# Attention scores on two row halves of the TensorE array, with regrouped row maxima

## The diff under test

The stacks of odd heads move to partitions 64 to 96 of the query and key stacks; even heads stay at 0 to 32. Each product of an even head is followed by that of an odd head, which writes another PSUM bank. The maxima of a batch are made in eight groups of four heads over two banks (1,024 elements a partition for the second token tile, 512 for the first) in place of twelve groups in one bank each. Batch 0 alternates banks 2-3 and 4-5; later batches use 4-5 alone, so a group waits for the reduction of the one before it. Units 2 and 5 have two groups, one ahead of the weigh and one behind; the other units have one. The stacks and the maximum rows go by twice as many DMAs of half the size. Ahead of the loop, the keys of batch 1 move behind batch 0's first two groups of maxima, one of four warming products goes, the warming products between groups are smaller, and batch 0's first two units get two warming products each.

```diff
-WARM_MAXIMA = 4
+WARM_MAXIMA = 3
+ODD = P // 2
-MAXU = 3 * H // 4
+MAXU = H // 2
+EARLY_MAXIMA, LATE_MAXIMA = {2: 0, 5: 4}, {2: 1, 3: 2, 4: 3, 5: 5, 6: 6, 7: 7}
...
-        qs = sb("qs", [SROWS, STACKS, H, T], F16)
-        ks = sb("ks", [SROWS, STACKS, H, T], F16)
+        qs = sb("qs", [ODD + SROWS, STACKS, H // 2, T], F16)
+        ks = sb("ks", [ODD + SROWS, STACKS, H // 2, T], F16)
-        EX = [PS[:, 2 * n:2 * n + 2, :].rearrange("p a b -> p (a b)") for n in range(2)]
+        EX = [PS[:, 2 * n:2 * n + 2, 0:T + P] for n in range(2)]
+        def max_banks(b, v):
+            first = 2 if b == 0 and v % 2 == 0 else 4
+            return PS[:, first:first + 2, :]
...
-                eng.dma_start((qs, ks)[n][DH * c:DH * c + DH, b % STACKS, :, :], parts[:, b % 2, n, part, :]).then_inc(
-                    stack_in[b % 2], 16)
+                for side in range(2):
+                    at = ODD * side + DH * c
+                    eng.dma_start((qs, ks)[n][at:at + DH, b % STACKS, :, :], parts[side::2, b % 2, n, part, :]).then_inc(
+                        stack_in[b % 2], 16)
...
         def scores(pe, b, par, u):
...
+            if b == 0 and u == 1:
+                pe.wait_ge(max_ok, MAXU - 1)
+            for first, keys_of in ((0, slice(0, P)), (P, slice(P, T))):
+                for side in range(2):
+                    of = slice(ODD * side, ODD * side + SROWS)
+                    at = slice(0, T) if first == 0 else slice(T, T + P)
+                    ins = pe.matmul(EX[u % 2][:, side, at], ks[of, b % STACKS, u, keys_of], qs[of, b % STACKS, u, first:T],
+                                    start=True, stop=True)
...
         def maxima(pe, b, par, v):
...
-            wait(pe, max_ok, n - 1)
-            bank = PS[:, 4 + v % 2, :]
-            g, r = v // 3, v % 3
+            wait(pe, max_ok, n - 1 if b == 0 else n)
+            g, tile = v // 2, 1 - v % 2
+            first, n = (P, T) if tile else (0, P)
+            for m in range(2):
+                for side in range(2):
+                    of = slice(ODD * side, ODD * side + 4 * DH)
+                    pe.matmul(max_banks(b, v)[:, side, n * m:n * m + n], qs[of, b % STACKS, 2 * g + m, first:first + P],
+                              ks[of, b % STACKS, 2 * g + m, 0:n], start=(m == 0), stop=False, skip_group_check=True)
+            for side in range(2):
+                ins = pe.matmul(max_banks(b, v)[:, side, 0:2 * n].rearrange("p (m k) -> p m k", m=2)[:, :, n - P:n],
+                                identb[:], causal[:], start=False, stop=True, skip_group_check=True)
...
-            keys(pe, 1)
             keep_warm(WARM_MAXIMA, 3)
             for i, par in steps(-1, B):
...
+                    if falls(i, u, -1, 2):
+                        pe.wait_ge(latT_sb, 2)
+                    if u in EARLY_MAXIMA and has(i + 1):
+                        maxima(pe, i + 1, 1 - par, EARLY_MAXIMA[u])
+                        if not has(i):
+                            keep_warm(1, 6, P)
                     if u >= 2 and has(i):
                         weigh(pe, i, par, u - 2)
...
-                    if u >= 2 and has(i + 1):
-                        for v in (2 * (u - 2), 2 * (u - 2) + 1):
-                            maxima(pe, i + 1, 1 - par, v)
-                            if not has(i):
-                                keep_warm(1, 3, T)
+                    if u in LATE_MAXIMA and has(i + 1):
+                        maxima(pe, i + 1, 1 - par, LATE_MAXIMA[u])
+                        if not has(i):
+                            keep_warm(1, 6, P)
+                    if falls(i, u, -1, 2):
+                        keys(pe, 1)
+                    if i == 0 and u < 2:
+                        keep_warm(2, 6)
...
         def row_max(dve, b, par, v):
...
+            g, tile = v // 2, 1 - v % 2
+            n = T if tile else P
+            dve.tensor_reduce(mx[:, par, tile, 4 * g:4 * g + 4].rearrange("p (m j) -> p m j", j=2),
+                              max_banks(b, v)[:, :, 0:2 * n].rearrange("p j (m k) -> p m j k", m=2),
+                              AX_X, ALU.max).then_inc(max_ok, 1)
...
+                    if falls(i, u, -1, 3):
+                        rotate(dve, 1, k_bank(1), k_pe, k_tmp, k_sum)
+                    if falls(i, u, -1, 4):
+                        low_half(dve, 1, 1, k_hi, k_ok)
...
                     if u >= 2 and has(i + 1):
-                        row_max(dve, i + 1, 1 - par, 2 * (u - 2))
-                        row_max(dve, i + 1, 1 - par, 2 * (u - 2) + 1)
+                        if u in EARLY_MAXIMA:
+                            row_max(dve, i + 1, 1 - par, EARLY_MAXIMA[u])
+                        row_max(dve, i + 1, 1 - par, LATE_MAXIMA[u])
```

More of the change, by code:

```diff
@@ L109, in build @@
         identb = sb("identb", [P, P], BF16)
-        ones16 = sb("ones16", [P, STACKS * H * T // P], F16)
-        causal = sb("causal", [P, 4, P], BF16)
+        ones16 = sb("ones16", [P, STACKS * H // 2 * T // P], F16)
+        causal = sb("causal", [P, 2, P], BF16)
         ast = sb("ast", [P, TT, 6])
@@ L357, in m_row @@
             wait(eng, sc_pe, UNITS * (b - STACKS + 1))
-            eng.dma_start(qs[4 * DH:SROWS, b % STACKS, 8 * half:8 * half + 8, :], mneg[:, half, :]).then_inc(
-                m_in[half], 16)
+            for side in range(2):
+                eng.dma_start(qs[ODD * side + 4 * DH:ODD * side + SROWS, b % STACKS, 4 * half:4 * half + 4, :],
+                              mneg[side::2, half, :]).then_inc(m_in[half], 16)
         def pad(eng, half):
@@ L374, in _ @@
             sp.wait_ge(ones_ok, 1)
-            sp.dma_start(ks[4 * DH:SROWS, :, :, :], ones16[:]).then_inc(ones_in, 16)
+            for side in range(2):
+                sp.dma_start(ks[ODD * side + 4 * DH:ODD * side + SROWS, :, :, :], ones16[:]).then_inc(ones_in, 16)
             sp.wait_ge(soft_ok, 1)
@@ L415, in negate @@
             act.wait_ge(m_pe, 2 * b + half + 1)
-            wait(act, m_in[half], 16 * b)
+            wait(act, m_in[half], 32 * b)
             act.activation(mneg[:, half, :], MISC[0:H // 2, 0:T], ACT.Copy, scale=-1.0).then_inc(m_neg, 1)
@@ L420, in high_half @@
             act.wait_ge(total, b + 1)
-            wait(act, stack_in[b % 2], 128 * (b // 2))
+            wait(act, stack_in[b % 2], 256 * (b // 2))
             act.activation(parts[:, b % 2, n, 0, :], qk[:], ACT.Copy).then_inc(high, 1)
@@ L508, in _ @@
             normed(act, 1)
-            high_half(act, 1, 1, k_sum, k_hi)
             for i, par in steps(-1, B):
@@ L515, in _ @@
                         wait(act, av_pe, n - RING + 1)
-                        act.activation(probs[:, u % RING, :], EX[u % 2][:, 0:CHUNK],
+                        act.activation(probs[:, u % RING, :].rearrange("p (j c) -> p j c", j=2), EX[u % 2],
                                        ACT.Exp, scale=SCALE).then_inc(exp_ok, 1)
@@ L548, in _ @@
                         high_half(act, i + 2, 0, q_sum, q_hi)
+                    if falls(i, u, -1, 3):
+                        high_half(act, 1, 1, k_sum, k_hi)
                     if u == 4 and has(i) and has(i + 2):
@@ L632, in mask @@
             pool.wait_ge(exp_ok, n + 1)
-            settle(pool, n)
-            for blocks in (p[:, 0:2 * T].rearrange("p (h q) -> p h q", h=2)[:, :, 0:P],
-                           p[:, 2 * T:CHUNK].rearrange("p (h q) -> p h q", h=2)):
+            heads = p.rearrange("p (j c) -> p j c", j=2)
+            for blocks in (heads[:, :, 0:P], heads[:, :, T:T + P]):
                 pool.affine_select(out=blocks, in_=blocks, compare_op=ALU.is_ge, fill=0.0, base=0,
@@ L646, in _ @@
             pool.affine_select(out=causal[:], in_=causal[:], compare_op=ALU.is_ge, fill=-1.0e30, base=0,
-                               pattern=[[0, 4], [-1, P]], channel_multiplier=1).then_inc(ids, 1)
+                               pattern=[[0, 2], [-1, P]], channel_multiplier=1).then_inc(ids, 1)
             pool.memset(ones16[:], 1.0).then_inc(ones_ok, 1)
@@ L772, in scores @@
             if u == 0:
-                pe.wait_ge(m_in[0], 16 * (b + 1))
+                pe.wait_ge(m_in[0], 32 * (b + 1))
             if u == 4:
-                pe.wait_ge(m_in[1], 16 * (b + 1))
+                pe.wait_ge(m_in[1], 32 * (b + 1))
             wait(pe, exp_ok, n - 1)
[L777 to L782, removed]
+            if b == 0 and u == 1:
[6 more added lines that the diff above has]
+                                    start=True, stop=True)
             ins.then_inc(sc_pe, 1)
@@ L794, in weigh @@
                 out = weighted(b)[:, h // 8]
-                pe.matmul(out, vst[:, par, 0, h, :], probs[:, u % RING, T * j:T * j + T], start=(h % 8 == 0),
+                pe.matmul(out, vst[:, par, 0, h, :], probs[:, u % RING, (T + P) * j:(T + P) * j + T], start=(h % 8 == 0),
                           stop=False, skip_group_check=True)
```

(24 more changed lines are left out.)

## The computation

```python
q = (x @ Wq.T).reshape(b, t, N_HEADS, HEAD_DIM).transpose(0, 2, 1, 3)      # 16 heads of 8
latent = layernorm(x @ Wdkv.T, ln_g, ln_b)                                  # 64 features
k = (latent @ Wuk.T).reshape(b, t, N_HEADS, HEAD_DIM).transpose(0, 2, 1, 3)
v = (latent @ Wuv.T).reshape(b, t, N_HEADS, HEAD_DIM).transpose(0, 2, 1, 3)
q, k = apply_rope(q), apply_rope(k)
scores = jnp.einsum('bhqd,bhkd->bhqk', q, k) / np.sqrt(HEAD_DIM)
scores = jnp.where(causal, scores, -jnp.inf)
attn = jax.nn.softmax(scores, axis=-1)
out = jnp.einsum('bhqk,bhkd->bhqd', attn, v).transpose(0, 2, 1, 3).reshape(b, t, D_MODEL)
x = x + out @ Wo.T
x = x + moe(rmsnorm(x, norm2_w), gate_w, gate_b, W1, b1, W2, b2)            # argmax of 4 experts
```

## Baseline

| what | value |
|---|---|
| device time, median of 3 runs | 366.85 us (363.78 to 371.4) |
| the profiled execution | 368.28 us, span 366.6 us, granted TensorE clock 0.923 |
| busy over the span | PE 87%, PEld 61%, DVE 58%, POOL 45%, ACT 34% |
| 105 to 175 us, busy of 70 us | PE 69.2 us, DVE 44.0 us, ACT 31.2 us, POOL 28.3 us |
| row maxima on DVE | L1184 x64, 685 ns each; L1187 x32, 691 ns each (512 elements a partition) |
| row maxima in 105 to 175 us | 32 of them, with 12 a batch: a batch takes about 26 us |
| scores of one unit (L778, L781) | first at 151.45 us, the work behind them at 151.88 us |
| "weigh" of one unit (L795, L797) | 152.84 to 154.25 us |
| DVE in units 1 and 2 of a batch | busy from 147.97 us to the reductions at 151.13 us |

### Profiler output for the unedited kernel

The page is one execution under the profiler, slowest core; times in us unless marked ns, Lnnn a source line. Parts: engine busy times, 40 slices in busy tenths (PEclk is TensorE's granted clock), DMA queues, the critical chain, the costliest instruction groups (busy, mean ns, idle before and its releaser), DMA issues. The chain is left out here.

```text
span 366.6 us, 6545 instructions
## 1 busy us (share of the span) xinstructions
PE 318.5 (87%) x1937; PEld 223.9 (61%) x1938; DVE 212.3 (58%) x597; ACT 122.9 (34%) x290; POOL 163.3 (45%) x342
## 2 busy tenths in 40 slices
PE   1778777798999999999999989999999975688893
PEld 1423374355666767777667757767767852487883
DVE  4868246364344783883785695684754664255551
ACT  1022122213223535444434534434425421233330
POOL 8598142104213516426514714615427364156664
PEclk9989956598599999999989999999999996899999
DMA  8900211610011011012011011011000013232210
GB/s 279 351 1 1 73 31 29 68 18 4 0 30 30 0 30 29 2 29 58 5 29 31 31 29 30 31 30 32 29 2 30 2 44 100 58 96 85 86 53 18
DMA packets 18509, 17.52 MB, mean 48 GB/s; under 512 B 2080, under 2 KB 16416, under 8 KB 18352
## 3 DMA queue, kind: packets, MB, share of 16 engines
q1 hardware_dynamic: 14576, 8.84, 12.0%
q10 hardware_dynamic: 2528, 5.16, 4.2%
q0 software_dynamic: 1376, 3.16, 2.6%
HBM read 8.77 MB, written 4.29 MB: 36 GB/s over the span
## 5 line engine op out<-in xcount | busy, mean ns | idle before, releaser
L636 POOL TENSOR_SCALAR_AFFINE_SELECT arena<-arena 128x256 f32<-128x256 f32 x128 | 50.4, 419 | 124.9 <-ACT arena L516 124.7
L795 PE MATMUL PS<-arena,vst 128*128 128x256 f32 x256 | 82.8, 406 | 1.0 <-POOL arena L636 1.0
L516 ACT ACTIVATE arena<-PS 128x768 f32<-128x768 f32 x64 | 51.9, 811 | 86.8 <-PE PS L781 86.3
L797 PEld LDWEIGHTS PS<-arena,vst 128*128 128x128 f32 x256 | 50.4, 197 | 7.4
L1184 DVE TENSOR_REDUCE mx<-PS 128x2 f32<-128x512 f32 x64 | 42.8, 685 | 20.5 <-PE PS L816 20.3
L797 PE MATMUL PS<-arena,vst 128*128 128x128 f32 x256 | 50.7, 281 | 0.0
L795 PEld LDWEIGHTS PS<-arena,vst 128*128 128x128 f32 x256 | 40.3, 196 | 7.4 <-issue 2.0
L1169 DVE RECIPROCAL iv<-avs 64x128 f32<-64x128 f32 x32 | 30.1, 945 | 16.1 <-ACT avs L535 14.3
L1096 PE MATMUL PS<-second,vst 128*128 x152 | 32.2, 300 | 0.7 <-ACT vst L582 0.7
L1187 DVE TENSOR_REDUCE mx<-PS 128x4 f32<-128x512 f32 x32 | 22.1, 691 | 16.6 <-PE PS L823 16.4
L929 PE MATMUL PS<-fx,w 128*128 128x512 f32 (+1 forms) x64 | 28.8, 576 | 0.0
(11 more groups left out here) (204 smaller groups left out, 550.0 us busy)
## 6 DMA issues: line engine op xcount, KB each, us to landing
vst<-sorted_rows SPq DMA_DIRECT2D x19, 128.5 KB, 2.0
qs<-parts SPq DMA_DIRECT2D x32, 64.0 KB
ks<-parts SPq DMA_DIRECT2D x30, 64.0 KB
w<-pack ACTq DMA_DIRECT2D x1, 1040.5 KB, 9.5
X<-x SPq DMA_DIRECT2D x4, 256.0 KB, 8.4
second<-pack ACTq DMA_DIRECT2D x4, 256.0 KB, 10.3
w<-pack ACTq DMA_DIRECT2D x1, 674.0 KB, 7.4
sorted_rows<-blank SPq DMA_DIRECT2D x5, 128.5 KB, 5.2
```

The lines of the kernel that those rows point to most:

```text
L516: act.activation(probs[:, u % RING, :], EX[u % 2][:, 0:CHUNK], ACT.Exp, scale=SCALE).then_inc(exp_ok, 1)
L636: pool.affine_select(out=blocks, in_=blocks, compare_op=ALU.is_ge, fill=0.0, base=0, pattern=[[0, 2], [1, P]], channel_multiplier=-1).then ...
L795: pe.matmul(out, vst[:, par, 0, h, :], probs[:, u % RING, T * j:T * j + T], start=(h % 8 == 0), stop=False, skip_group_check=True)
L797: ins = pe.matmul(out[:, P:T], vst[:, par, 1, h, :], probs[:, u % RING, 2 * T + P * j:2 * T + P * j + P], start=False, stop=(h % 8 == 7), ...
```

## Forecast, written ahead of the run

TensorE's gapless in-order stream was taken as the bound, as long as VectorE keeps up. From 366.85 us, 13 for the loop, 6 ahead of batch 0 and 1 for the clock came off: about 347 us, range 336 to 359.

## Measured

Change in run time: +5.2%.

The changed kernel takes 385.43 us (median of 4, 384.84 to 386.72) against 367.87 us (median of 4, 363.78 to 371.4): ratio 1.052, 95% interval 1.042 to 1.062, so it is slower by 5%. The forecast was 347 us. Executions of one kernel differ by up to some 3%, and the ratios and intervals in this document take only those within 1.5% of the fastest, so they differ a little from the quotient of the medians.

What follows compares the result with a forecast made beforehand.

Steps and rivals of the forecast that it cites:

- What is saved on TensorE's stream: Batch loop: score products for maxima 1.9 us, scores 1.4 us less, mask products 0.4 us back; 2.9 us a batch saved.
- The stretch ahead of batch 0: Before the loop: keys moved behind, one warming product fewer, eight groups for twelve; first scores about 6 us earlier.
- The 1 us for the clock in batch 0: Clock of 0.64 from 95 to 105 us costs about 3.5 us; extra warming products may give 1 us net.
- The waits given back: Later groups wait for the previous group's reduction: 1.2 us a batch lost, leaving 1.7, or 13 us over eight batches.
- the guess of one to two us: Unit 2: VectorE is backlogged until about 151.1 us, so TensorE would stand for one to two us.
- The clock in the loop: Batch loop: the sum has no term for a slower clock behind the new waits.
- The way to the other side: Row halves don't run side by side: loop saves nothing, 13 us lost, time near 373 us; slower given 0.06.

## Review

### Why the prediction was wrong

The main cause: TensorE stands for VectorE's reductions, and its clock falls behind the pauses. In units 2 and 5 the second group of maxima waits for the reduction of the first, which uses the same two banks. In VectorE's program order that reduction comes late: in unit 2 behind softmax work, in unit 5 behind the second residual, which itself waits for products ("finish") that TensorE issues only after the first group and the weigh, the product with the values. The waits are 29.0 us in the loop over the batches, and 44.4 us of that loop ran at half clock (1.2 GHz), against 17.1 us before. The changed kernel took 385.4 us, and the forecast was 347 us (336 to 359). With the early reductions moved ahead of that work in VectorE's program, and nothing else changed, the kernel took 354.7 us in place of 385.4 us.

- **What is saved on TensorE's stream** was forecast as 2.9 us a batch, 23 us over eight. The step held in size: without pauses and slow clock the loop's work fell by an estimated 24.3 us. That it came so close is in part luck, since two errors in it work against each other: the forecast counted eight batches of maxima where the loop makes seven, and it charged 0.42 us for a group's two mask products, which took 0.33 us in the trace. Four score products of 256 columns take 0.32 us on two row halves where two took 0.32 us on one. "TensorEngine Tiling (Array Packing)" in the Trainium skill, section Overview, gives up to 2x for contractions of up to 64 rows; the trace agrees with that. Its section Restrictions and Gotchas says that different row tiles can't use one PSUM bank at the same time, so two heads side by side need two banks; no run here tried it otherwise.
- **The stretch ahead of batch 0** was forecast as 6 us shorter, and the first scores start 5.2 us earlier. The 1 us for the clock in batch 0 was under-sized: from its first scores to batch 1's it takes 25.8 us in place of 30.4 us, and the time at half clock in it is 3.4 us in place of 13.7 us, which is worth an estimated 5 us.
- **The waits given back** are the step that failed first. The forecast had 1.2 us a batch, with the reduction of unit 5 nearly covered by the weigh of 1.41 us. It compared the weigh with the reduction's own length (forecast 1.2 us, measured 1.22 us), and not with when VectorE's program comes to it. Measured were 29.0 us over the seven batches whose loop makes maxima, 0.5 us in batch 0 and 3.7 to 6.0 us in each other. The second group of unit 5 stands for 1.78 us in batches 1 to 5 and 1.72 us in batch 6, with VectorE itself idle for finish, and the first one for 0.4 to 0.8 us more. In unit 2 the guess of one to two us held in batches 1, 2 and 5 (1.5 to 1.7 us); it was 3.4, 3.3 and 2.4 us in batches 3, 4 and 6.
- **The clock in the loop** was taken as unchanged. It costs an estimated 13.7 us (27.3 us more at half clock), on top of 30.6 us more idle time. Filling the pauses with products of zeros, behind the same waits, brought the time from 385.4 to 371.7 us, with 11.1 us of it in the loop, and the time at half clock from 44.4 to 13.7 us. "TensorE: Matmul & The Clock Gate" in the Trainium skill, section A second HAM failure mode: psum-queue depth-cycling, describes a kernel whose short idle times between groups of matmuls make the clock swing; the trace agrees.
- **The way to the other side** that the forecast named, row halves that don't run side by side, isn't what happened. The kernel became slower with the halves at work. With one bank for each group and the wait of before, on the same stacks and DMAs, it took 363.6 us, with a loop clock of 1.00 in its trace, and with all products on both halves and only the early reductions moved it took 354.7 us at 0.97; so halves and doubled DMAs are not the cause.
- **The wait by itself is dear.** With only that wait put into the kernel before, it took 450.7 us (one run). That the change asks for it at all comes from the two banks that a group now fills; that it costs so much comes from where the groups and their reductions stand. With one group in each unit and the same wait, the time was 358.3 us, with 0.4 us of waits for reductions, though with 11.2 us of new waits for the keys' stack.

With the early reductions moved, TensorE still stands 1.96 and 1.85 us in unit 2 of batches 3 and 4. The trace shows VectorE coming late there from a wait of 5.4 and 5.3 us for GpSimd one unit earlier; no run tested that. The part behind the loop was 2.4 us longer than before, with 19.3 us at half clock against 11.7 us. Why is open: in the other runs that time varies from 12 to 19 us.

### What to carry to other kernels

Before a buffer goes from double to single, don't compare durations: walk the reader's program from the write to the read, and look for anything in between that waits for work which the writer issues later. A pause on a full TensorE also has to be priced with the slow clock behind it, here an estimated 13.7 us on top of 30.6 us. Then see whether the order can be changed on the engine with slack: here that was worth 31 us, from 385.4 to 354.7 us.

### What the runs showed of the hardware that I had not expected

Short pauses between dense work went with a low clock: the kernel before with the single wait (one run) had 36.3 us of waits for reductions in 282.4 us of loop, most of them near 0.8 us and none above 1.6 us, and its clock there was 0.80, with 112.6 us at half clock. Without pauses longer than 1.3 us, the loop with one bank for each group ran 198 us at 1.00. The loop of the changed kernel has twelve waits for reductions of 1.5 to 3.4 us, two in each of batches 1 to 6, and its clock was 0.90, although TensorE was busy 191 of 227 us. Nine of the twelve had a stretch at 1.2 GHz begin within 1.6 us of their end. The other three did not, among them the longest of all (3.41 us), so the length of a single pause alone does not decide it.
